# Step sizes of the odd scan directions from a turned view, rounding split between engines, and GpSimd drives for scan chunks 4, 8 and 12

### Which function is being tuned?

```python
x0 = x.reshape(B, D, L)                                # D = 48, L = 256
x1 = x.transpose(0, 1, 3, 2).reshape(B, D, L)          # the turned order
xs = jnp.stack([x0, x1, x0[..., ::-1], x1[..., ::-1]], axis=1)   # 4 directions
x_dbl = jnp.einsum('bkdl,kcd->bkcl', xs, x_proj_weight)
dts, Bs, Cs = jnp.split(x_dbl, [R, R + N], axis=2)     # R = 6, N = 16
dts = jnp.einsum('bkrl,kdr->bkdl', dts, dt_projs_weight)
A = -jnp.exp(A_logs).reshape(K, D, N)
delta = jax.nn.softplus(dts + dt_projs_bias[None, :, :, None])
def step(h, inp):
    u_t, d_t, B_t, C_t = inp
    h = jnp.exp(d_t[..., None] * A) * h + (d_t * u_t)[..., None] * B_t[:, :, None, :]
    y = jnp.einsum('bkdn,bkn->bkd', h, C_t)
    return (h, y)
```

### Which lines change?

Three things. The step sizes of the odd directions are multiplied from `xb`, read with a stride in turned order, and no longer from the turned copy `xbt`; the wait for `xbt` comes after all step sizes. The high part of phase 2's step sizes is written by VectorE before the first drive, not by ScalarE after decay 3, and GpSimd makes their low part between weighing 0 and drive 3; the low part of `du` stays between weighing 1 and weighing 2. GpSimd makes the drives of chunks n = 3, 7 and 11 (the fourth, eighth and twelfth), not 3 and 9, each before weighing n - 2, and ScalarE copies the replicated `du` of these chunks.

```diff
-        POOL_DRIVES = (3, 9)
+        POOL_DRIVES = (3, 7, 11)
...
                     mm = pe.matmul(bank[2 * pair + half][odd * HB:(odd + 1) * HB, 0:HT], wdt[rows, pair, odd * HB:(odd + 1) * HB],
-                                   (xb, xbt)[odd][rows, :], start=True, stop=True)
+                                   turned(xb[rows, :]) if odd else xb[rows, :], start=True, stop=True)
...
             step_sizes(0, 0)
-            pe.wait_ge(S["xbt_set"], 1)
             step_sizes(0, 1)
             step_sizes(1, 0)
             step_sizes(1, 1)
+            pe.wait_ge(S["xbt_set"], 1)
             pe.wait_ge(S["wrep_set"], 1)
...
             copy_drive(3)
             decays(3)
-            act.activation(dl_hl[:, 0, 1, moving_steps(1)], delta[:, 1, moving_steps(1)], ACT.Copy).then_inc(S["dl_hi"], 1)
...
             for d in TURN[0]:
                 copied_bc(dve.tensor_copy, d, 0).then_inc(S["b_first"], 1)
+
+            dve.wait_ge(S["delta_set"], 2)
+            dve.tensor_copy(dl_hl[:, 0, 1, moving_steps(1)], delta[:, 1, moving_steps(1)]).then_inc(S["dl_hi_last"], 1)
...
             def lower_bits(phase):
                 steps = moving_steps(phase)
-                pool.wait_ge(S["dl_hi"], phase + 1)
                 pool.tensor_tensor(dl_hl[:, 1, phase, steps], delta[:, phase, steps], dl_hl[:, 0, phase, steps].bitcast(F32), ALU.subtract).then_inc(S["dl_lo"], 1)
                 pool.wait_ge(S["dl_lo"], phase + 1)
+
+            def lower_inputs(phase):
                 pool.wait_ge(S["du_hi"], phase + 1)
...
             for n in range(LAST):
+                if n == 1:
+                    pool.wait_ge(S["weighed_set"], n)
+                    pool.wait_ge(S["dl_hi_last"], 1)
+                    lower_bits(1)
                 if n + 2 in POOL_DRIVES:
...
                 if n == 2:
                     pool.wait_ge(S["weighed_set"], n)
-                    lower_bits(1)
+                    lower_inputs(1)
```

More of the change, by code:

```diff
@@ L243, in build @@
             "av1_copied sums_mm rden1_set normed1 proj1_mm l1_out wd_mm wd_set z_mm xbt_set xdup_act xdup_pool bc_mm b_first c_first bc_copied delta_set du_set "
-            "dl_hi dl_lo du_hi du_lo dl_rep du_rep dt_bias_set decay_set drive_set drive_copied drive_pool state_set weighed_set weighed_first last_weighed y_mm dl_rep_first du_rep_first b_mm state_first decay_first signed_dve signed_pool "
+            "dl_hi dl_lo du_hi du_lo dl_rep du_rep dt_bias_set dl_hi_last decay_set drive_set drive_copied drive_pool state_set weighed_set weighed_first last_weighed y_mm dl_rep_first du_rep_first b_mm state_first decay_first signed_dve signed_pool "
             "signs_set sed_mm sed_gelu out_set "
@@ L1576, in _ @@
             lower_bits(0)
+            lower_inputs(0)
             pool.wait_ge(S["delta_set"], 2)
```

### What does the profiler show before the change?

The page is one execution under the profiler, slowest core; times in us unless marked ns, Lnnn a source line. Parts: engine busy times, 40 slices in busy tenths (PEclk is TensorE's granted clock), DMA queues, the critical chain, the costliest instruction groups (busy, mean ns, idle before and its releaser), DMA issues. The chain is left out here.

```text
span 91.2 us, 1990 instructions; the slowest of 8 cores (90.7 to 91.2 us)
## 1 busy us (share of the span) xinstructions
PE 81.8 (90%) x722; PEld 50.9 (56%) x722; DVE 61.8 (68%) x186; ACT 55.9 (61%) x133; POOL 37.8 (41%) x61
## 2 busy tenths in 40 slices
PE   6999899999999998979998989969999798989880
PEld 2475234637667684336754758556666344477460
DVE  1054999996994975994034589999998965283611
ACT  5145833998397667578563987784566513473760
POOL 6930378900000400022002766989999940072000
PEclk9999999999999999999999999999999999999999
DMA  1999999000000000000000000000000000000001
GB/s 40 152 253 289 295 278 356 23 4 0 0 0 0 0 0 0 7 0 0 0 7 0 0 0 0 4 7 0 4 0 0 7 0 0 0 0 0 7 0 25
DMA packets 984, 4.01 MB, mean 44 GB/s; under 512 B 119, under 2 KB 343, under 8 KB 974
## 3 DMA queue, kind: packets, MB, share of 16 engines
q1 hardware_dynamic: 974, 3.88, 15.1%
HBM read 3.82 MB, written 0.06 MB: 43 GB/s over the span
## 5 line engine op out<-in xcount | busy, mean ns | idle before, releaser
L552 PE MATMUL psum<-idle 128*128 128x512 bf16 x65 | 20.4, 393 | 0.3 <-DVE qk_unit L1226 0.3
L472 POOL TENSOR_TENSOR weighed<-state,rep 128x512 f32<-128x512 f32 x10 | 12.5, 1278 | 0.9 <-DVE state L1419 0.6
L1155 ACT ACTIVATE psum<-psum,a_col 128x256 f32<-128x256 f32 (+1 forms) x24 | 9.4, 449 | 5.1 <-PE psum L872 4.7
L1430 DVE TENSOR_TENSOR_SCAN state<-psum,drive 128x512 f32<-128x512 f32 x9 | 10.7, 1212 | 0.7 <-POOL drive L461 0.5
L552 PEld LDWEIGHTS psum<-idle 128*128 128x128 bf16 x65 | 6.0, 101 | 5.3 <-issue 1.5
L893 PE MATMUL psum<-weighed,in_scan 128*64 128x128 f32 x96 | 7.6, 286 | 0.8 <-POOL weighed L472 0.7
L893 PEld LDWEIGHTS psum<-weighed,in_scan 128*64 128x64 f32 x96 | 5.1, 135 | 3.2 <-POOL weighed L472 2.2
L1535 POOL TENSOR_SCALAR xp<-scaled,halved,in_conv 48x128 f32<-48x128 f32 x2 | 1.0, 480 | 12.3 <-DVE scaled L295 12.2
L461 DVE TENSOR_TENSOR drive<-psum,rep 128x512 f32<-128x512 f32 x9 | 5.8, 671 | 0.0
L1107 ACT ACTIVATE prob<-psum 128x512 f32<-128x512 f32 x8 | 4.6, 596 | 1.6 <-PE psum L796 1.1
L273 ACT ACTIVATE sq<-psum 112x128 f32<-112x128 f32 x4 | 1.1, 278 | 6.9 <-PE psum L893 2.9
(11 more groups left out here) (246 smaller groups left out, 194.9 us busy)
## 6 DMA issues: line engine op xcount, KB each, us to landing
in_window<-w_window SPq DMA_DIRECT2D x1, 921.5 KB, 7.6
in_scan<-w_scan SPq DMA_DIRECT2D x1, 894.5 KB, 11.9
in_mix<-w_mix SPq DMA_DIRECT2D x1, 850.5 KB, 13.2
in_conv<-w_conv SPq DMA_DIRECT2D x1, 688.5 KB, 9.1
in_qk<-w_qk SPq DMA_DIRECT2D x1, 237.1 KB, 4.0
in_first<-w_first SPq DMA_DIRECT2D x1, 105.0 KB, 2.2
out<-o_sb SPq DMA_DIRECT2D x1, 56.0 KB, 1.6
in_step<-w_step SPq DMA_DIRECT2D x1, 31.5 KB
```

Source lines behind the costliest of these rows:

```text
L472: return engine.tensor_tensor(weighed[:, n % NB, :, :], state[:, n % NB, :, :], c.unsqueeze(1).to_broadcast([128, CB, TOK]), ALU.mult)
L552: pe.matmul(bank[free][:, 0:quarters * 128], idle[:, :], idle[:, :].unsqueeze(1).to_broadcast([128, quarters, 128]), start=True, stop=True)
L1155: a = act.activation(decay_block(n, i)[:, part], decay_block(n, i)[:, part], ACT.Exp, scale=a_col[:, e:e + 1])
L1430: dve.tensor_tensor_scan(flat[0], decay_at(n)[:, 0:CB * TOK][:, ::way], flat[1], 0.0, ALU.mult, ALU.add).then_inc(S["state_set"], 1)
```

### How long did it take before?

| what | value |
|---|---|
| time, median of 3 runs | 93.07 us (92.97 to 93.25) |
| the profiled execution: its own time | 92.96 us |
| its span on the slowest core | 91.2 us (all cores 90.7 to 91.2) |
| busy: TensorE, VectorE, ScalarE, GpSimd | 81.8, 61.8, 55.9, 37.8 us |
| granted TensorE clock | 1.0 in all 40 slices of the span |
| drive of one chunk by VectorE (L461, 128 x 512) | 9 of them, mean 671 ns |
| weighing of one chunk by GpSimd (L472, 128 x 512) | 10 of them, mean 1278 ns |
| scan of one chunk by VectorE (L1430, 128 x 512) | 9 of them, mean 1212 ns |

### What was predicted before the run?

VectorE and GpSimd were taken to pace the scan layer, its end moving with GpSimd's full queue. 1.49 - 0.84 - 0.1 = 0.55 us later gave an expected 93.55 us, 0.5 us slower, within 92.9 to 93.9 us.

### Faster or slower?

The edit cost 0.95% of the run time.

| what | before | changed |
|---|---|---|
| time on record, median | 93.16 us of 4 executions | 94.23 us of 4 executions |
| ratio changed / before | | 1.0095, interval 1.0049 to 1.0141 |
| both measured again, median | 93.26 us of 11 executions | 94.46 us of 6; ratio 1.0114, interval 1.0050 to 1.0177 |
| profiled execution, its own time | 92.96 us | 93.73 us |
| span of the slowest core in it | 91.2 us | 91.9 us |

What follows compares the result with a forecast made beforehand.

Steps and rivals of the forecast that it cites:

- The cost of the extra drive: GpSimd's full queue in the scan layer: one more drive takes 1.49 us, from 67.35 to 68.84 us in the profile before.
- The move of the low part ahead of drive 3: GpSimd's full stretch: the step sizes' low part, 0.74 us and a gap of about 0.1, moves into a pause, minus 0.84 us.
- VectorE doesn't keep its saving: VectorE at scan 7: drive 7 from GpSimd ends near 65.3 us, so the 0.67 us saved is lost and scan 7 starts unchanged.
- The end of the layer moves with GpSimd: End of scan layer: TensorE's sum over weighing 9 starts 0.06 us after it, the last four sums follow in order.
- the start of the layer: Start of scan layer: the turned view spares the wait for the turned copy, at most 0.12 us, counted as minus 0.1 us.
- forecast sum: GpSimd's terms in the scan layer: 1.49 - 0.84 - 0.1 = 0.55 us later.
- the cast on VectorE: Start of scan layer: rounding on VectorE falls into a wait for the first replicated inputs and costs about nothing.

### Why the time rose by more than forecast

**What set the time.** The forecast was 0.5 us slower; by the ratio it was 0.9 us. The main cause is that the change puts one more drive on GpSimd, whose queue was already full from weighing 2 to weighing 10. With the changed kernel's drives put back from chunks 3, 7, 11 to 3, 9, the ratio to the kernel before went from 1.0095 to 0.9931, and the scan layer became 1.39 us shorter (26.33 to 24.94 us). With those drives alone, and TensorE's waits filled with products of zeros, the kernel took 1.0153 of the time before, and its scan layer was 1.35 to 1.38 us longer on every core. The slot of one drive in GpSimd's queue is 1.48 us in the trace, 1.27 us of work and the steps to and from its neighbours. The other two parts give back 0.68 us of it (25.62 to 24.94 us), so the layer is 0.71 us longer in all.

**The cost of the extra drive, forecast as 1.49 us on GpSimd: right.** With the drives alone GpSimd took 17.41 us from the start of weighing 1 to the end of weighing 10 (58.07 to 75.48 us), against 15.94 us before (58.15 to 74.09 us): 1.47 us more. At the end of the layer 1.35 us of it showed.

**The move of the low part ahead of drive 3, forecast as 0.84 us off: nearly right.** With the rounding moved alone, weighing 2 started 0.75 us earlier against the first step-size product, and the layer was 0.77 us shorter; that kernel took 0.9893 of the time before. The low part's slot is 0.82 us (0.74 us and a step of 0.08 us), and it overruns the pause that it fills by 0.06 us, 0.08 us in the changed kernel.

**VectorE doesn't keep its saving: right, though its wait was put too short.** It makes a drive less, and scan 7 waits 0.88 us for the drive from GpSimd. It starts at 65.72 us, where the forecast had near 65.3 us. VectorE didn't set the end of the changed kernel's layer: its last weighing ended at 74.02 + 0.42 = 74.44 us, and GpSimd's at 74.99 us.

**The end of the layer moves with GpSimd: right only in part.** Before the change, TensorE's last sum waited for VectorE's last weighing, which ended at 74.42 us, 0.33 us behind GpSimd's at 74.09 us. That covers 0.1 us of GpSimd's delay: GpSimd ends 0.82 us later against the first product, and the layer is 0.71 us longer.

**The step that failed: the start of the layer.** It was a term of minus 0.1 us in the forecast sum, because TensorE no longer waits for the turned copy, and nothing was put against it for the cast on VectorE, which was to fall into a wait. It came out as 0.15 us later. Each half was measured alone. The turned view alone gave nothing (1.0005; 25.59 against 25.62 us): the wait that it spares is paid in the step-size products, of which half read with a stride: their median rose from 269 and 294 ns to 355 ns. The cast alone was free at the start, as forecast: it took 0.28 us and the first scan started when it did. Together they cost. With both, the B replication starts 0.15 us later against the first product, VectorE's two copies of B after it, and the cast then starts 0.14 us behind GpSimd's subtraction instead of 0.08 us ahead of it. It lasted 0.73 us, the first drive came behind it, and the first scan started 0.09 us later. Weighing 1 starts 8.95 us after the first product in the changed kernel and 8.80 us before, 0.15 us later where I had 0.1 us earlier. About half of it is this late start (0.07 us at weighing 0) and the other half the low part's overrun of its pause (0.08 us). That moves the forecast sum on GpSimd from 0.55 to 0.80 us, and the trace has 0.82 us at the end of weighing 10 (25.56 us after the first product against 24.74 us).

The Trainium skill's page "SBUF — State Buffer", section "Who interferes with whom", says that VectorE and GpSimd share a pair of ports, that a VectorE cast in its two-port mode takes it, and that the one that comes first holds it while the other waits. The order of the two and the times here agree with that: the cast goes from 0.28 to 0.73 us when GpSimd is first, and the subtraction from 0.72 to 0.79 us when the cast is. The longer cast came again when the drives were put back and the other two parts stayed (0.74 us). The wait isn't quite as strict as that, since the late cast ended 0.15 us behind the subtraction, less than its own 0.28 us.

**What isn't settled.** The layer is 0.71 us longer and the profiled execution 0.77 us slower (0.8%), while the two ratios are 1.0095 and 1.0114. Both intervals hold 1.008, so the difference of 0.1 to 0.3 us may be chance. By the layer alone the time would be 93.8 us (93.07 + 0.71 us) and the forecast of 93.55 us would have missed by 0.2 us. The cause of the rest, up to the measured 94.23 us, stays open.

There is a candidate, the clock. TensorE waits longer for GpSimd than before, and the granted clock of some cores falls to 1.2 GHz behind it. With the three drives alone, the clock fell on six of the eight cores (mean 0.96 on two of them and 0.98 on four) and the kernel took 1.0279 of the time before; with the waits filled none fell in the layer and it took 1.0153, though from two executions and with an interval that touches the other. The layer shows it more clearly: 28.45 and 28.47 us on the two cores with the longer fall, 26.97 to 27.00 us on all eight with the waits filled. In the changed kernel a fallen core showed in both profiles, one of eight and two of eight, and in the kernel before in none. In the changed kernel the fall cost 0.1 to 0.15 us of the layer: core 0 of the first profile had a granted clock of 0.57 from 69 to 73 us and took 26.47 us, beside 26.30 to 26.36 us on the others. Its span, 91.7 us, wasn't the longest only because it had started the layer early.

The clock doesn't account for the slower executions of the first measurement. Their slowest cores took 92.4 to 92.5 us, where most took 91.6 to 91.9 us, and had mean clocks of 0.993 to 1.000. What held these cores up isn't known; single late cores with such clocks occur in the kernel before too (92.2 us at a mean of 0.995, where most took 91.0 to 91.4 us). The changed kernel with filled waits wasn't tried.

### What carries over to other kernels?

Before work is moved to an engine because it is idle on average (GpSimd is busy 41% of the span), ask of the stage itself whether its queue has a gap there; the price is the whole slot from end to next start, here 1.48 us for 1.27 us of work, while the engine that is relieved may only wait. Moving work from the full stretch into an existing pause is worth nearly its whole slot (0.77 us of 0.82 us here), if the pause is as long as the work and the steps on both sides of it. Two small changes of which neither alone makes the start later need to be tried together, since one can push the other into an overlap with a neighbour. And a kernel that makes TensorE wait longer can pay twice, by its clock: with the three GpSimd drives alone two cores lost 1.5 us more in the layer than the slot cost. Look also at which engine ends last: another engine's later end (by 0.33 us) covered 0.1 us of the loss here.

### What did the runs show of the hardware?

- A VectorE cast of 112 x 255 took 0.28 us when it began 0.08 us ahead of a GpSimd subtraction with two SBUF inputs, and 0.73 us when it began 0.14 us behind.
- With half of the sixteen TensorE products of 48 x 128 (float32) reading the moving side at a step of 16 elements, the median of the set was 355 ns, against 269 and 294 ns where all read contiguously.
- TensorE's granted clock fell from 2.4 to 1.2 GHz on some cores and not on others at a like load. With the three GpSimd drives alone TensorE was busy 2.93 us of 4 us on one core, and then the clock was at 1.2 GHz for 6.8 us; on another core it was busy 2.67 us of 4 us with no fall. With the waits filled, 3.69 us of 4 us busy, no core's clock fell in the scan layer.
- The fallen clock made the scan layer 0.1 to 0.2 us longer where it lasted 3.4 us, and 1.5 us longer where it lasted 6.8 us (27.09 to 27.17 us and 28.45 to 28.47 us, against 26.97 us at full clock).
- The Trainium skill's page "TensorE: Matmul & The Clock Gate", section "Part 1: The HAM clock gate", has the two levels and ties them to how busy TensorE has been. The traces agree: the clock fell in the scan layer only in kernels in which TensorE waits longer for GpSimd (1.69 us ahead of the sum over weighing 9 and not 0.53 us, in the changed kernel). In the 8 us ahead of the fall with the three drives alone, TensorE was idle for no more than 0.82 us at a stretch.
